# A transformer kernel on eight cores: measured prices and a table of turned-over choices in the plan that orders its work

## The chip, the cores and the metric

The kernel runs as one program on the eight cores of one Trainium2 chip. Two cores share one batch element: both compute its whole causal attention stack, and each finishes one half of the tokens. Each core has five engines that run side by side and wait for each other by semaphores: PE (TensorE, matmul), ACT (ScalarE), DVE (VectorE), POOL (GpSimd) and SP (SyncE, which issues nearly all DMAs). The metric is the device time of the slowest core, in microseconds; the time before is the median of three runs.

## The reference

The input has 4 batch elements of 1024 tokens and 128 features. Four parts follow each other, each with a residual and a layer norm after it:

- four causal attention layers with 16 heads of 8 features and a linear position bias, each followed by a 128-512-128 network with gelu (pre-norm, a layer norm at the end);
- a ternary network: `gelu(h2(gelu(h1(silu(w1 x) * (w2 x)))))`, then `w3`, with 512 hidden features;
- a differential attention over all 1024 keys, without a mask;
- a mixture of 8 experts with 512 hidden features, of which the best one is kept for each token.

```
for i in range(L):
    xn = layer_norm(x, ln1_w[i], ln1_b[i])
    x = x + mha(xn, mask, in_proj_w[i], in_proj_b[i], out_proj_w[i], out_proj_b[i])
    xn = layer_norm(x, ln2_w[i], ln2_b[i])
    h = jax.nn.gelu(xn @ ffn1_w[i].T + ffn1_b[i], approximate=False)
    x = x + (h @ ffn2_w[i].T + ffn2_b[i])
```

## The kernel before

**Tiling.** The 1024 tokens are eight tiles of 128, in three blocks of 4, 2 and 2 tiles. The 16 heads are four teams of four. A *unit* is one team's attention in one block of one layer; there are 48 causal units and 12 differential ones. Each unit computes its scores twice on PE: once by rows (task `score`, L1347, with causal masks at L1376), from which DVE takes the row maxima straight from PSUM (`maxima`, L1836 and L1830); and once turned (task `turned`, L1360), with the negated maxima fed in as extra rows, so that ACT only has to take an exp from PSUM (`exp`, L1698). PE then multiplies the probabilities with the values (task `values`, L1405).

**Half arrays.** A head's keys stand in 64 partitions, so a `score` or `turned` matmul uses 64 of PE's 128 rows. Each task fills one PSUM bank with matmuls of one half (method `Unit.half`). The plan may issue two such tasks of opposite halves as one step, a *pair*, whose matmuls the function `fill` interleaves; otherwise a bank is issued as a *single*. Seven banks go round among all tasks that need one; a bank is free again when its reader on DVE or ACT is done.

**The side work** of a block (class `Side`) runs between the units: transpose, output projection, norm, first network layer (`hidden`, L1459), gelu on ACT (L1655), second network layer (`ffn2`, L1467), norm, then queries, keys and values of the next layer. Each of these takes a bank too.

**What sets the order.** Nothing is ordered at run time. While the program is built, the class `Plan` plays the kernel through with a price for every task and a rank for each, and writes down one list for each engine; each engine then issues its list in that order and waits by semaphores. `TAIL` is added to a task's price before its followers may start, `HOP` is the way to another engine, `TABLE` a change of ACT's function table, `SWITCH` PE's change from one kind of work to another. On ACT, DVE, POOL and SP the ready task of the best rank goes first (`issue`). On PE (`issue_tensor`) a fill goes first when fewer than two banks are open for reading or a run of up to three fill steps has begun, else the best ranked other task; `next_fill` chooses between `score` and `turned`: a pair of one each where it can, else the kind with fewer open banks:

```
starved = self.open["score"] + self.open["turned"] < 2
if not (pick and (starved or 0 < self.fills < RUN)):
...
fewest = sorted(may, key=lambda w: self.open[w])
```

Of the kernel before, what the change touches and what calls it, by code (L numbers as in the profile page):

```python
# [13 lines left out]
P = 128  # L14
# [10 lines left out]
FF = 512  # L25
# [51 lines left out]
TAIL = {"PE": 0.12, "ACT": 0.07, "DVE": 0.06, "POOL": 0.05, "SP": 0.0}  # L77
SWITCH = 0.10
TABLE = 1.28
# [6 lines left out]

def act_cost(cols):
    return 0.11 + cols * 0.00083


def dve_cost(cols):
    return 0.07 + cols / 960
# [171 lines left out]

class Plan:
# [6 lines left out]
    def __init__(self):  # L272
        self.tasks, self.followers, self.order, self.bank, self.lodger = {}, {}, {}, {}, {}
        self.totals, self.totals_at, self.start = {}, {}, {}
        self.sequence = {"score": [], "turned": []}
# [17 lines left out]
    def run(self):  # L293
# [15 lines left out]
        while self.left:  # L309
            assert self.events, "no task can start"  # L310
            soonest = min(self.events)
            self.events.remove(soonest)
            now = max(now, soonest)
# [38 lines left out]
    def issue(self, engine, now):  # L352
# [3 lines left out]
        if not can:  # L356
            return False
        task = can[0]
# [50 lines left out]
    def next_fill(self, can, free):  # L409
# [17 lines left out]
        fewest = sorted(may, key=lambda w: self.open[w])  # L427
        for what in fewest:
# [15 lines left out]
def make_plan(units, sides):  # L444
# [13 lines left out]
    def norm(who, which, nt, after, rank=1, spread=True):  # L458

        for t in range(nt):  # L460
            add("DVE", ("stats", who, which, t), 0.28, after, rank, signals=(f"stats{chain_of(who)}",))
        add("DVE", ("moments", who, which), 0.16 * nt + 0.25, [("stats", who, which, t) for t in range(nt)], rank,
            signals=(f"moments{chain_of(who)}",) * nt + (f"var{chain_of(who)}",))
        add("POOL", ("root", who, which), 0.4 + 0.15 * nt, [("moments", who, which)], 0, signals=(f"rstd{chain_of(who)}",))
        for t in range(nt):
            add("DVE", ("norm", who, which, t), 0.34, [("root", who, which)], rank, signals=(f"xhat{chain_of(who)}",))
# [13 lines left out]
    for a in sides:  # L480
        k, c, nt, W = a.index, a.chain, a.nt, a.W
        behind = [("v", a.prev.index)] if a.prev and a.prev.project is not None else []
        if a.ffn is not None:
# [10 lines left out]
            item(("proj", k), 0.05 + 0.22 * nt, [("copy", k, "turn")] + weights, ("add", k, "proj"))  # L494
            add("DVE", ("add", k, "proj"), dve_cost(W) + 0.03, [("proj", k), ("bias", k)], 1, signals=("added",), frees=("proj", k))
# [11 lines left out]
            add("DVE", ("add", k, "ffn2"), dve_cost(W) + 0.03, [("ffn2", k, nt - 1), ("bias2", k)], 1, signals=("added",),  # L507
# [7 lines left out]
        if a.project is not None:  # L515
# [12 lines left out]
            item(("v", k), 0.05 + 0.22 * nt, [("copy", k, "turn2")], ("v_out", k))  # L528
# [5 lines left out]
            add("DVE", ("q_out", k), dve_cost(W) + 0.1, [("q", k)] + done, 1, signals=("added",), frees=("q", k))  # L534
            add("ACT", ("k_out", k), act_cost(W) + 0.09, [("k", k)] + done, 0, signals=("emptied",), frees=("k", k))
            old = [("values", u.index, len(u.groups) - 1) for u in of_block[CAUSAL, l - 2, NBLK - 1][-1:]] if l > 1 else []
            add("DVE", ("v_out", k), 2 * dve_cost(W // 2) + 0.06, [("v", k)] + old, 2, signals=("added",) * 2, frees=("v", k))
# [13 lines left out]
    def attend(u):  # L551
        n = u.index
        for i, b in enumerate(u.banks):
# [9 lines left out]
            add("PE", ("score", n, i), cols / 2400 + 0.04 * marks, needs, 9, signals=("ring_full",), takes=True,  # L563
# [7 lines left out]
        add("DVE", ("found", n), 0.22 + 0.1 * u.later, ready + was + before, 0, signals=("max_found",) * (1 + u.later))  # L571
# [5 lines left out]
        add("DVE", ("max_out", n), 0.2, [("turn_max", n)] + ([("max_rows", n - 2)] if n >= 2 else []), 0, signals=("ring_free",),  # L577
            frees=("turn_max", n))
        add("SP", ("max_rows", n), 0.6, [("max_out", n)] + ([("exp", n - TEAMS, len(u.st) - 1)] if u.later else []), 0, lands=2.1)
        for i, b in enumerate(u.st):  # L580
# [3 lines left out]
            add("PE", ("turned", n, i), u.seen(i) / 2400 + 0.04 * marks, [("max_rows", n)] + tern, 9, signals=("st_full",),  # L584
# [26 lines left out]
        add("DVE", ("copy_out", g), 0.15 + u.nt * 0.076, [("turn_out", g)] + [("normalise", b) for b in before], 2,  # L611
# [20 lines left out]
    for m in range(2):  # L632
        for i in range(FT):
            add("ACT", ("w_hi", m, i), act_cost(FF), late("later"), 8, signals=("w_hi",))
            add("POOL", ("w_lo", m, i), pool_cost(FF), [("w_hi", m, i)], 8, signals=("w_lo",))
    for h in range(2):
# [4 lines left out]
        for f in range(FT):  # L641
# [7 lines left out]
            add("ACT", ("mul_hi", h, f), act_cost(HALF), [("mul", h, f)] + pv, 1, signals=("mul_hi",))  # L649
            add("DVE", ("mul_lo", h, f), dve_cost(HALF) + 0.06, [("mul_hi", h, f)], 1, signals=("mul_lo",))  # L650
        for which, from_ in (("h1", "mul"), ("h2", "g1")):
            for f in range(FT):
                split = [("w_lo", int(which == "h2"), g) for g in range(FT)]
                item((which, h, f), 2.66, [(from_ + "_lo", h, g) for g in range(FT)] + split, ("g" + which[1], h, f), 3 + h)
                add("ACT", ("g" + which[1], h, f), act_cost(HALF) + 0.1, [(which, h, f)], 2, signals=("g" + which[1],),
                    frees=(which, h, f), table="gelu")
                if which == "h1":
                    add("ACT", ("g1_hi", h, f), act_cost(HALF), [("g1", h, f)], 1, signals=("g1_hi",))
                    add("DVE", ("g1_lo", h, f), dve_cost(HALF) + 0.06, [("g1_hi", h, f)], 1, signals=("g1_lo",))
        for i in range(2):  # L660
            item(("w3", h, i), 2.35, [("g2", h, f) for f in range(FT)], ("t_scale", h, i), 3)
            add("DVE", ("t_scale", h, i), dve_cost(2 * P) + 0.03, [("w3", h, i)], 1, signals=("t_scaled",), frees=("w3", h, i))
            add("DVE", ("t_add", h, i), dve_cost(2 * P) + 0.03, [("t_scale", h, i)], 1, signals=("t_sum",))
            for t in range(2 * i, 2 * i + 2):
                add("DVE", ("t_stats", h, t), 0.28, [("t_add", h, i)], 1, signals=("t_stats",))
        was = [("pk3", 0, i) for i in range(2)] if h else []
        moved = [("keys", 0, part) for part in range(3)] if h else []
        for i in range(2):
            mine = range(2 * i, 2 * i + 2)
            add("DVE", ("t_moments", h, i), 0.4, [("t_stats", h, t) for t in mine], 1, signals=("t_moments",) * 2 + ("t_var",))  # L670
# [1607 lines left out]
```

## Time and profile before

| | |
|---|---|
| time, median of 3 runs | 794.57 us (791.7 to 805.45) |
| span of the profiled execution, slowest core | 793.4 us |
| spans of the eight cores | 784.0 to 793.4 us |
| PE busy | 741.8 us, 93% |
| DVE busy | 609.8 us, 77% |
| ACT busy | 568.8 us, 72% |
| POOL busy | 209.2 us, 26% |

The profiled execution has no separate time beside its span; the span is 1.2 us below the median. Matmuls are pipelined, and the profile counts PE as busy whether one half of the array works or both. Where a wait is for several things, the profile names the one that came last in its records.

### The profile page before, as it was taken

How to read it: one execution, taken by the hardware profiler on the slowest of the kernel's cores; microseconds unless marked ns; L12 is line 12 of the kernel's file. 1: busy time of each engine (PE TensorE's matmuls, PEld its weight loads, DVE VectorE, ACT ScalarE, POOL GpSimd, SP SyncE). 2: the span in 40 equal slices, each digit the busy share in tenths (PEclk: the TensorE clock that was granted, in tenths of full speed). 3: DMA queues.
4: the chain of work that ended last, by engine and by line, in shares of the span. 5: the costliest groups of instructions: out<-in, count | busy, mean ns of one | idle time of the engine just before them, and what ended most of it. 6: DMA issues, size and time to landing. Idle time of an engine off the chain costs nothing.

```text
span 793.4 us, 20495 instructions; the slowest of 8 cores (784.0 to 793.4 us)
## 1 busy us (share of the span) xinstructions
PE 741.8 (93%) x8060; PEld 445.7 (56%) x8060; DVE 609.8 (77%) x1509; ACT 568.8 (72%) x1104; POOL 209.2 (26%) x325
## 2 busy tenths in 40 slices
PE   7899999999999999999999999988878998998996
PEld 6555455655545655655555555545746643343996
DVE  5799999999788798878998889844376769992443
ACT  3277988889877888887878877896353485569552
POOL 2232533414403312432331530231112321401000
PEclk9799999999999999999999999999998997899999
DMA  8454303100101210010310010020121120000000
GB/s 179 101 147 145 93 14 81 26 23 6 42 2 34 59 43 3 22 26 9 82 47 2 24 50 2 9 82 7 54 54 61 53 62 2 1 2 2 1 7 8
DMA packets 38558, 33.06 MB, mean 42 GB/s; under 512 B 6976, under 2 KB 33600, under 8 KB 38208
## 3 DMA queue, kind: packets, MB, share of 16 engines
q1 hardware_dynamic: 37600, 30.97, 14.4%
q8 instruction: 65, 1.06, 0.6%
q10 hardware_dynamic: 864, 0.79, 0.5%
q14 instruction: 29, 0.24, 0.1%
HBM read 16.23 MB, written 0.26 MB: 21 GB/s over the span
## 4 chain that ended last, share of the span: by engine, by line
PE 71%; DVE 12%; ACT 10%; issue 5%; DMA 1%; SPq 1%; POOL 0%; POOLq 0%; DVEq 0%; ACTq 0%
PE psum L1405 18%; PE psum L1347 10%; PE psum L1360 10%; DVE parts L1836 7%; ACT probs L1698 6%; PE psum L1467 4%; PE psum L1459 4%; PE psum L1376 4%; PE psum L1529 2%; PE psum L1430 2%; PE psum L1531 2%; PE psum L1530 2%; PE psum L1491 2%; PE psum L1611 2%; PE psum L1518 1%
## 5 line engine op out<-in xcount | busy, mean ns | idle before, releaser
L1698 ACT ACTIVATE probs<-psum 128x512 f32<-128x512 f32 (+1 forms) x736 | 375.4, 587 | 95.2 <-PE psum L1360 53.8
L1836 DVE TENSOR_REDUCE parts<-psum 128x4 f32<-128x512 f32 (+1 forms) x704 | 400.5, 618 | 35.3 <-PE psum L1347 23.5
L1405 PE MATMUL psum<-probs,v_aug 128*18 128x256 f32 (+3 forms) x2816 | 192.4, 387 | 7.7 <-ACT probs L1698 7.0
L1347 PE MATMUL psum<-k_buf,q_buf 64*128 64x512 bf16 (+3 forms) x896 | 190.3, 344 | 6.7 <-DVE parts L1836 3.3
L1360 PE MATMUL psum<-q_buf,k_buf 64*128 64x256 bf16 (+3 forms) x1408 | 188.2, 277 | 3.7 <-DVE parts L1836 2.5
L1376 PE MATMUL psum<-eye,later 64*128 64x128 bf16 (+1 forms) x1280 | 113.4, 208 | 0.0
L1347 PEld LDWEIGHTS psum<-k_buf,q_buf 64*128 64x128 bf16 x896 | 59.9, 95 | 86.1 <-DVE parts L1836 31.4
L1405 PEld LDWEIGHTS psum<-probs,v_aug 128*18 128x18 f32 x2816 | 65.2, 98 | 74.3 <-issue 21.6
L1360 PEld LDWEIGHTS psum<-q_buf,k_buf 64*128 64x128 bf16 x1408 | 72.5, 95 | 60.8 <-issue 19.0
L1376 PEld LDWEIGHTS psum<-eye,later 64*128 64x128 bf16 x1280 | 83.1, 96 | 21.5 <-issue 1.5
L1175 POOL CAST max_bf<-neg_max 128x8 bf16<-128x8 f32 (+1 forms) x60 | 11.9, 199 | 222.6 <-DVE neg_max L1846 206.6
L1211 POOL TENSOR_TENSOR o_rec<-o_sum,minus_one 128x16 f32<-128x16 f32 (+1 forms) x15 | 53.8, 3585 | 47.7 <-DVE o_sum L1871 47.5
L1830 DVE TENSOR_REDUCE parts<-psum 128x4 f32<-128x512 f32 (+1 forms) x96 | 52.6, 591 | 2.9 <-PE psum L1376 2.3
L1467 PE MATMUL psum<-f,hid 128*128 128x128 f32 x256 | 39.2, 299 | 5.0 <-ACT hid L1655 3.1
L1467 PEld LDWEIGHTS psum<-f,hid 128*128 128x128 f32 x256 | 33.5, 203 | 10.8 <-DVE parts L1836 7.4
L1802 ACT ACTIVATE k_buf<-psum,eb 128x256 f32<-128x256 f32 x64 | 24.7, 490 | 19.9 <-PE psum L1603 18.3
L1459 PE MATMUL psum<-xnT,f 128*128 128x256 f32 (+1 forms) x96 | 36.6, 487 | 0.5 <-ACT probs L1698 0.2
L1251 POOL TENSOR_TENSOR rstd<-var_eps,neg_half 128x2 f32<-128x2 f32 (+1 forms) x30 | 24.3, 810 | 37.7 <-DVE var_eps L1913 34.7
L1649 ACT ACTIVATE hid<-psum,lcols 128x256 f32<-128x256 f32 (+1 forms) x48 | 25.4, 550 | 7.0 <-PE psum L1459 6.3
L1871 DVE COPY o_sum<-psum 128x144 f32<-128x144 f32 (+1 forms) x28 | 9.6, 343 | 25.3 <-PE psum L1425 25.1
L2152 DVE TENSOR_TENSOR xhat<-psum,lrows 128x256 f32<-128x256 f32 x16 | 6.8, 424 | 27.5 <-PE psum L1611 27.5
L1214 POOL TENSOR_TENSOR attn<-o_sum,o_rec 128x128 f32<-128x128 f32 (+1 forms) x28 | 13.2, 471 | 52.8 <-DVE o_rec L1877 51.6
(197 smaller groups left out, 964.2 us busy)
## 6 DMA issues: line engine op xcount, KB each, us to landing
q_buf<-q_part SPq DMA_DIRECT2D x60, 64.0 KB, 2.1
k_buf<-k_part SPq DMA_DIRECT2D x30, 128.0 KB, 2.4
q_buf<-q_part SPq DMA_DIRECT2D x24, 128.0 KB, 2.4
k_buf<-k_part SPq DMA_DIRECT2D x48, 64.0 KB, 2.1
f<-in_layer_f SPq DMA_DIRECT2D x8, 256.0 KB, 3.3
th<-in_tern_h SPq DMA_DIRECT2D x2, 1024.0 KB, 8.5
f<-in_moe_w SPq DMA_DIRECT2D x8, 256.0 KB, 4.4
th<-in_moe_w SPq DMA_DIRECT2D x8, 256.0 KB, 3.4
```

Of the source, the lines that this page charges most:

```text
L1211: nc.gpsimd.tensor_tensor(o_rec[:, p, 0:nt], sums[:, :, :, HD], minus_one[:, 0:nt, :], ALU.pow).then_inc(A["o_step"], 1)
L1347: mm = nc.tensor.matmul(b[:, col:col + m], queries_of(u)[rows, pair, r * P:(r + 1) * P], k_buf[rows, u.layer % 2, pair, kb * HALF:kb * HAL ...
L1360: mm = nc.tensor.matmul(b[:, col:col + w], k_buf[rows, u.layer % 2, pair, j * P:(j + 1) * P], queries_of(u)[rows, pair, c0:u.W], start=beg ...
L1376: return nc.tensor.matmul(dst, later[rows, turned, part, :], ones, start=False, stop=ends)
L1405: mm = nc.tensor.matmul(bank(PV_BANK)[32 * h:32 * h + SUMS, c0:u.W], v_augs[u.layer % 2][:, j, u.team // 2 * TEAM + h, (HD + 1) * u.part:( ...
L1459: nc.tensor.matmul(dst[:, 0:a.W], f1[:, a.ffn, f * P:(f + 1) * P], turned_of(a), start=True, stop=True)\
L1467: mm = nc.tensor.matmul(dst[:, token_cols(t)], hids[a.chain][:, f, token_cols(t)], f2[:, a.ffn, f, :], start=f == 0, stop=f == FT - 1)
L1649: nc.scalar.activation(dst, src, ACT.Identity, bias=bias_, scale=scale_).then_inc(C["emptied"], 1)
L1698: nc.scalar.activation(probs[:, at % PROBS, 0:u.seen(i)], b, ACT.Exp).then_inc(A["exp_done"], 1)
L1802: nc.scalar.activation(experts_hidden(b, n)[:, f, :], src, ACT.Gelu_apprx_tanh, bias=eb1[:, n, f:f + 1])\
L1830: taken = nc.vector.tensor_reduce(parts[:, r, h:h + 3:2, c:c + m // P], b[:, 0:2 * m].rearrange("p (h c k) -> p h c k", h=2, k=P), op=ALU. ...
L1836: taken = nc.vector.tensor_reduce(parts[:, r, h, c:c + m // P], b[:, col:col + m].rearrange("p (c k) -> p c k", k=P), op=ALU.max, axis=AX.X)
```

## The change

Three things change, all in the plan. First, prices: `TAIL`, `TABLE`, `act_cost`, and the prices of some forty kinds of tasks get new numbers; a 512-column exp falls from 0.535 to 0.477 us and its tail on ACT rises from 0.07 to 0.12, a `stats` on DVE falls from 0.28 to 0.19, one layer-2 matmul group on PE rises from 0.95 to 0.97. Second, a class `Dice` makes numbers from a seed; the seed is read from the table `TURNS`, one entry for every 25 us of planned time, and a seed of 0 turns nothing over. Third, one in twenty of the plan's choices is turned over by it, at three places: on ACT, DVE, POOL and SP a ready task of another kind goes before the first ranked one; on PE "a fill first" becomes "other work first" or the reverse; and between `score` and `turned` the kind with more open banks goes first. While the list is made, the question is asked 2197 times and answered with yes 101 times (54 and 27 times on PE, 20 times on the others). Every task does what it did.

```diff
-TAIL = {"PE": 0.12, "ACT": 0.07, "DVE": 0.06, "POOL": 0.05, "SP": 0.0}
+TAIL = {"PE": 0.17, "ACT": 0.12, "DVE": 0.08, "POOL": 0.03, "SP": 0.0}
-TABLE = 1.28
+TABLE = 1.42
...
+STRETCH, FLIP = 25.0, 0.05
+TURNS = (13, 1, 58, 0, 21, 21, 23, 10, 51, 38, 2, 0, 17, 40, 0, 5, 34, 41, 1, 42, 11, 0, 8, 62, 35, 34, 2, 19)
 def act_cost(cols):
-    return 0.11 + cols * 0.00083
+    return 0.05 + cols / 1200
...
+class Dice:
+    def __init__(self, turns):
+        self.turns, self.stretch, self.turn, self.value = turns, -1, 0, 0
+    def turned_over(self, now):
+        stretch = int(now // STRETCH)
+        if stretch != self.stretch:
+            self.stretch, self.turn = stretch, self.turns[stretch] if stretch < len(self.turns) else 0
+            self.value = self.turn
+        if not self.turn:
+            return False
+        self.value = (self.value * 1103515245 + 12345) % 2 ** 31
+        return (self.value >> 8) < FLIP * 2 ** 23
...
+        others = [t for t in can if t[0] != can[0][0]]
+        if others and self.dice.turned_over(now):
+            can = others + [t for t in can if t[0] == can[0][0]]
         task = can[0]
...
         starved = self.open["score"] + self.open["turned"] < 2
+        if pick and self.dice.turned_over(now):
+            starved = not starved
...
         fewest = sorted(may, key=lambda w: self.open[w])
+        if len(may) == 2 and self.dice.turned_over(self.now):
+            fewest = fewest[::-1]
...
-            add("DVE", ("stats", who, which, t), 0.28, after, rank, signals=(f"stats{chain_of(who)}",))
+            add("DVE", ("stats", who, which, t), 0.19, after, rank, signals=(f"stats{chain_of(who)}",))
...
-                add("PE", ("ffn2", k, t), 0.95, [("gelu", k)] + ([("ffn2", k, t - 1)] if t else []), 0,
+                add("PE", ("ffn2", k, t), 0.97, [("gelu", k)] + ([("ffn2", k, t - 1)] if t else []), 0,
...
-            add("PE", ("score", n, i), cols / 2400 + 0.04 * marks, needs, 9, signals=("ring_full",), takes=True,
+            add("PE", ("score", n, i), cols / 2400 + 0.01 + 0.045 * marks, needs, 9, signals=("ring_full",), takes=True,
```

Lines of the changed kernel stand 31 further down where the engines issue: L1347 becomes L1378, L1360 L1391, L1376 L1407, L1405 L1436, L1467 L1498.

The first place is PE in layer 0, block 0, ahead of the first `ffn2` (L1467: `f` is its weight, `hid` the gelu's result). Before:

```order
L1347 MATMUL psum<-k_buf,q_buf 128x384
L1376 MATMUL psum<-eye,later 128x64 x2
L1347 MATMUL psum<-k_buf,q_buf 128x512 x3
L1467 MATMUL psum<-f,hid 128x128 x4
L1347 MATMUL psum<-k_buf,q_buf 128x512
```

The same place in the changed kernel:

```order
L1378 MATMUL psum<-k_buf,q_buf 128x384
L1407 MATMUL psum<-eye,later 128x64 x2
L1378 MATMUL psum<-k_buf,q_buf 128x512 x3
L1436 MATMUL psum<-probs,v_aug 18x256 x8
L1498 MATMUL psum<-f,hid 128x128 x4
L1378 MATMUL psum<-k_buf,q_buf 128x512 x2
```

A whole values step (L1436) now stands between the three score banks and `ffn2`.

The second place is PE in layer 2, block 0, where the values of the previous block's end and of this block (`probs`, `v_aug`) alternate with fills. Before, from the output projection (`wo`) on:

```order
L1446 MATMUL psum<-wo,xnT 128x128 x2
L1347 MATMUL psum<-k_buf,q_buf 128x512 x2
L1360 MATMUL psum<-q_buf,k_buf 128x128 x2
L1360 MATMUL psum<-q_buf,k_buf 128x384 x2
L1376 MATMUL psum<-eye,later 128x2x64 x4
L1347 MATMUL psum<-k_buf,q_buf 128x512
L1405 MATMUL psum<-probs,v_aug 18x512 x4
```

In the changed kernel, from the same kind of values step of this block on:

```order
L1436 MATMUL psum<-probs,v_aug 18x512 x4
L1391 MATMUL psum<-q_buf,k_buf 128x512 x2
L1407 MATMUL psum<-eye,later 128x64 x4
L1378 MATMUL psum<-k_buf,q_buf 128x512 x2
L1391 MATMUL psum<-q_buf,k_buf 128x128 x2
L1391 MATMUL psum<-q_buf,k_buf 128x384 x2
L1407 MATMUL psum<-eye,later 128x2x64 x4
L1436 MATMUL psum<-probs,v_aug 18x384 x4
```

Before, a run of five banks ends with one lone score bank ahead of the values; in the changed order the run here holds six banks, three pairs. Counted over PE's whole order, with the half of each bank taken from `Unit.half`: 300 runs of fills before and 284 after; 512 pairs and 448 singles before, 572 and 328 after; banks that have no partner of the other half in their run, 172 before and 148 after.

## Rows read from the trace of the kernel before

**Rows 1.** The page, part 1: busy us, share, instructions of each engine.
```profile
PE 741.8 (93%) x8060; PEld 445.7 (56%) x8060; DVE 609.8 (77%) x1509; ACT 568.8 (72%) x1104; POOL 209.2 (26%) x325
```
**Rows 2.** The cores: span and mean granted clock of TensorE.
```profile
core 4: 793.4 us, clock 0.965
...
core 6: 784.0 us, clock 0.980
```
**Rows 3.** Windows: stretch, length, busy us of each engine, clock, DMA share.
```profile
0.00:45.00 45.00, 37.84 (x296) 27.79 (x300) 30.83 (x89) 14.99 (x30) 10.71 (x36) 0.85 0.60 138
...
45.00:535.00 490.00, 473.26 (x6002) 267.52 (x5997) 426.22 (x1039) 408.16 (x786) 156.60 (x220) 0.99 0.15 42
...
535.00:628.00 93.00, 82.21 (x361) 56.81 (x361) 49.23 (x114) 39.78 (x65) 14.52 (x22) 0.94 0.12 37
...
652.00:735.00 83.00, 74.05 (x726) 29.99 (x726) 63.32 (x138) 56.29 (x113) 18.82 (x35) 0.88 0.01 2
```
**Rows 4.** Waits of PE, whole span: total us, times, longest.
```profile
PE psum L1405 <- ACT probs L1698: 7.0, 15, 1.6
...
PE psum L1529 <- DVE mul_lo L1989: 4.2, 2, 3.9
...
PE psum L1347 <- DVE parts L1836: 3.3, 14, 0.5
```
**Rows 5.** Timeline of PE, 299 to 301 us: start, duration, instruction, count.
```profile
299.35 0.39 PE L1347 MATMUL psum<-k_buf,q_buf 64*128 64x512 bf16 x2
299.58 0.38 PE L1360 MATMUL psum<-q_buf,k_buf 64*128 64x128 bf16 x4
...
299.91 0.38 PE L1347 MATMUL psum<-k_buf,q_buf 64*128 64x512 bf16 x1
300.21 1.05 PE L1405 MATMUL psum<-probs,v_aug 128*18 128x512 f32 x8
301.20 0.39 PE L1347 MATMUL psum<-k_buf,q_buf 64*128 64x512 bf16 x1
```
**Rows 6.** Timeline of ACT, four exps in a row.
```profile
50.28 2.07 ACT L1698 ACTIVATE probs<-psum 128x512 f32<-128x512 f32 x4 [0.46 <-PE psum L1376]
...
53.71 0.60 ACT L1705 ACTIVATE o_sb<-psum 128x512 f32<-128x512 f32 x1
```
**Rows 7.** Timeline of DVE, statistics of four tiles.
```profile
105.87 0.85 DVE L1904 BATCH_NORM_STATS2 stats<-x 128x6 f32<-128x128 f32 x4
```
**Rows 8.** Timeline of PE, a values step followed by a transpose.
```profile
446.50 1.05 PE L1405 MATMUL psum<-probs,v_aug 128*18 128x512 f32 x8
447.37 0.22 PE L1417 MATMUL psum<-identb,max_bf 128*16 128x128 bf16 x1
```
**Rows 9.** Timeline of PE, two singles next to each other.
```profile
347.64 0.38 PE L1347 MATMUL psum<-k_buf,q_buf 64*128 64x512 bf16 x2
```
**Rows 10.** Timeline of PE, layer 0: the first ffn2 and its wait.
```profile
97.84 1.13 PE L1467 MATMUL psum<-f,hid 128*128 128x128 f32 x8 [0.90 <-ACT hid L1655]
```
**Rows 11.** Timeline of PE, layer 1: a bank wait, then the first ffn2.
```profile
230.79 0.39 PE L1347 MATMUL psum<-k_buf,q_buf 64*128 64x512 bf16 x1 [0.21 <-DVE parts L1836]
232.71 1.35 PE L1467 MATMUL psum<-f,hid 128*128 128x128 f32 x8 [1.54 <-DVE parts L1836]
```
**Rows 12.** Timeline of ACT: the gelu for which that ffn2 waits.
```profile
230.66 1.91 ACT L1655 ACTIVATE hid<-hid 128x2048 f32<-128x2048 f32 x1
```
**Rows 13.** Groups by line, PE, 45 to 535: busy, mean ns, idle before.
```profile
L1467 PE MATMUL psum<-f,hid 128*128 128x128 f32 x240 | 37.1, 301 | 5.0 <-ACT hid L1655 3.1 <-DVE parts L1836 1.7
```
**Rows 14.** Windows of low clock in the causal stretch; columns as in 3.
```profile
233.40:236.70 3.30, 3.30 (x18) 2.54 (x17) 2.40 (x4) 1.82 (x3) 0.37 (x2) 0.51 0.02 5
267.60:271.00 3.40, 3.40 (x16) 3.40 (x17) 2.03 (x5) 2.15 (x4) 0.60 (x1) 0.50 0.00 0
```
**Rows 15.** Waits of all engines, 45 to 535; PE's weight loads for scores.
```profile
PEld psum L1347 <- DVE parts L1836: 20.7, 43, 0.8
```
**Rows 16.** Timeline of DVE, six reductions of a 512-column bank in a row.
```profile
100.95 3.68 DVE L1836 TENSOR_REDUCE parts<-psum 128x4 f32<-128x512 f32 x6 [0.55 <-PE psum L1347]
```

More of the change, by code:

```diff
@@ L460, in norm @@
         for t in range(nt):
-            add("DVE", ("stats", who, which, t), 0.28, after, rank, signals=(f"stats{chain_of(who)}",))
-        add("DVE", ("moments", who, which), 0.16 * nt + 0.25, [("stats", who, which, t) for t in range(nt)], rank,
+            add("DVE", ("stats", who, which, t), 0.19, after, rank, signals=(f"stats{chain_of(who)}",))
+        add("DVE", ("moments", who, which), 0.065 * nt + 0.22, [("stats", who, which, t) for t in range(nt)], rank,
             signals=(f"moments{chain_of(who)}",) * nt + (f"var{chain_of(who)}",))
@@ L465, in norm @@
         for t in range(nt):
[L466 removed]
+            add("DVE", ("norm", who, which, t), 0.255, [("root", who, which)], rank, signals=(f"xhat{chain_of(who)}",))
         return [("norm", who, which, t) for t in range(nt)]
@@ L570, in attend @@
         before = [("sum_up", n - TEAMS)] if u.later else []
-        add("DVE", ("found", n), 0.22 + 0.1 * u.later, ready + was + before, 0, signals=("max_found",) * (1 + u.later))
+        add("DVE", ("found", n), 0.12 + 0.17 * u.later, ready + was + before, 0, signals=("max_found",) * (1 + u.later))
         add("POOL", ("split", n), 0.45, [("found", n)] + ([("turn_max", n - 2)] if n >= 2 else []), 0,
@@ L610, in attend @@
         before = ([g - 2] if g < first + 2 else [g - 4] if g < first + 4 else [g - 2]) if g >= 2 and not u.first else []
-        add("DVE", ("copy_out", g), 0.15 + u.nt * 0.076, [("turn_out", g)] + [("normalise", b) for b in before], 2,
+        add("DVE", ("copy_out", g), 0.07 + u.nt * 0.074, [("turn_out", g)] + [("normalise", b) for b in before], 2,
             signals=("ring_free",), frees=("turn_out", g))
@@ L633, in make_plan @@
         for i in range(FT):
-            add("ACT", ("w_hi", m, i), act_cost(FF), late("later"), 8, signals=("w_hi",))
+            add("ACT", ("w_hi", m, i), act_cost(FF) + 0.04, late("later"), 8, signals=("w_hi",))
             add("POOL", ("w_lo", m, i), pool_cost(FF), [("w_hi", m, i)], 8, signals=("w_lo",))
@@ L653, in make_plan @@
                 split = [("w_lo", int(which == "h2"), g) for g in range(FT)]
-                item((which, h, f), 2.66, [(from_ + "_lo", h, g) for g in range(FT)] + split, ("g" + which[1], h, f), 3 + h)
+                item((which, h, f), 2.75, [(from_ + "_lo", h, g) for g in range(FT)] + split, ("g" + which[1], h, f), 3 + h)
                 add("ACT", ("g" + which[1], h, f), act_cost(HALF) + 0.1, [(which, h, f)], 2, signals=("g" + which[1],),
@@ L711, in own_norm @@
         for t in range(OWN):
-            add("DVE", ("m_stats", which, b, t), 0.28, after, 1, signals=("m_stats",))
-        add("DVE", ("m_moments", which, b), 0.16 * OWN + 0.25, [("m_stats", which, b, t) for t in range(OWN)], 1,
+            add("DVE", ("m_stats", which, b, t), 0.19, after, 1, signals=("m_stats",))
+        add("DVE", ("m_moments", which, b), 0.36, [("m_stats", which, b, t) for t in range(OWN)], 1,
             signals=("m_moments",) * OWN + ("m_var",))
@@ L716, in own_norm @@
         for t in range(OWN):
-            add("DVE", ("m_norm", which, b, t), 0.34, [("m_root", which, b)], 1, signals=("m_xhat",))
+            add("DVE", ("m_norm", which, b, t), 0.255, [("m_root", which, b)], 1, signals=("m_xhat",))
         return [("m_norm", which, b, t) for t in range(OWN)]
```

65 lines of the change are left out of this document (33 added, 32 removed).

## The prediction

> **What bounds the kernel now.** I read the profile from the whole to the single matmul. The page comes first: PE is busy for 741.8 of 793.4 us, DVE for 609.8, ACT for 568.8 [rows 1]. That says TensorE, but not where. The cores differ by 9.4 us, and the longer span goes with the lower granted clock, 0.965 against 0.980 [rows 2]; the clock therefore belongs in the sum.
>
> The view by windows cuts the span into stages [rows 3]. From 45 to 535 us, the four causal layers, PE is busy for 473.3 of 490 us, and DVE for 426.2 and ACT for 408.2 beside it. Before and after that stretch PE has the larger holes: 7.2 us in the first 45, 10.8 from 535 to 628 (the ternary network), 9.0 from 652 to 735. The waits name the later holes: the longest is 3.9 us for mul_lo [rows 4], a link of one dependent chain, and there the order of PE reads almost alike in both kernels. So I leave everything outside 45 to 535 at zero, and cover nothing there: what is lost in the chains stays lost.
>
> Inside 45 to 535 the visible idle is 490 - 473.3 = 16.7 us. A reader could stop here and say that an order can win 16.7 us at most. That is too quick, because busy is not the same as filled: score and turned-score matmuls use 64 rows, half the array, and two of them can run side by side. In [rows 5] one half-array bank stands alone between two other pieces of work: it starts at 299.91 and the next piece at 300.21. It takes 0.30 us; the two in the first row of that group free the array after 0.23. PE counts as busy in both.
>
> **The change part by part.** No instruction is added or removed. Prices are replaced and some choices turned over, and both only move instructions; the DMA issues on SP are the same ones in another order, so nothing is costed for them. The new prices agree with the trace: four exps take 2.07 us [rows 6], and with 0.60 for the last one's whole duration the first three take 0.49 each, near the new 0.477 and not the old 0.535; four BATCH_NORM_STATS2 take 0.85 [rows 7], 0.19 each after the last one's 0.28, where the old price was 0.28. So the new order is built on times that the chip keeps, which is the reason to expect that its placing holds. What it moves, I take from the two orders, counted over all of PE:
>
> (a) *Fewer changes of kind.* Runs of bank fills go from 300 to 284. Entering a run: the same values step is followed by a fill after 0.99 us (300.21 to 301.20 in [rows 5]) and by a transpose after 0.87 [rows 8], so 0.12. Leaving one: 0.30 - 0.23 = 0.07. 16 x 0.19 = 3.0 us. Below, 0, if PE would have waited there anyway.
>
> (b) *Fuller halves.* Pairs go from 512 to 572, and banks issued singly from 448 to 328. If each single had cost a pass of its own, 60 passes x 0.23 = 13.8 us would go. But two singles of opposite halves that stand next to each other already share the array: [rows 9] are two separate entries of the order, and together they last 0.38 us, as long as the lone one in [rows 5]. Counted run by run, the banks that have no partner in the other half go from 172 to 148, and 24 x 0.23 = 5.5 us is what is left. I take 8.3, a third of the way up from 5.5: a single with masks or several pieces is issued whole before its neighbour can begin, so not all neighbours share as in [rows 9].
>
> The Trainium skill (TensorE: Matmul & The Clock Gate, Part 3: Packing small matmuls — row/col tiling) says that matmuls on different row groups run at the same time, about 4 ns apart, and never overtake one another. By that rule most of the pairing was there already and this term is 5.5, the total 772.6; by the plan's own count it is 13.8 and 764.3. The trace agrees with the rule in [rows 9].
>
> (c) *The wait for gelu.* ffn2 stands in PE's order where its gelu is not done. PE idles 0.90 us at 97.84 [rows 10] and 1.54 at 232.71 [rows 11]; there the profile names DVE, but the gelu ran from 230.66 for 1.91, to 232.57 [rows 12]. In all, L1467 waits 5.0 us in these windows [rows 13], of which 3.1 + 1.5 = 4.6 are gelu. In the changed order the first has a values step of 0.99 ahead of it that was not there, longer than the 0.90. The side at 232.71 gets one more values step and two more turned banks. Gone: 4.6, below 2.3. Late next is the bank that DVE must free, 0.21 in [rows 11], which is in (d).
>
> (d) *The other waits of PE in 45 to 535:* 16.7 - 4.6 = 12.1 us, mostly for a bank that a reduction must free or for the exps of a values step [rows 4]. An order with true prices does not aim at them one by one, so I take half, 6.0, with 0 and 12.1 as ends.
>
> (e) *The clock.* From 233.4 to 236.7 it was granted at 0.51, level 1.2 GHz, with PE busy for all 3.3 us [rows 14]; PE had stood for 1.54 us just before [rows 11]. With (c) gone I let this one go: half of 3.3, 1.7 us. The one at 267.6 is left; ends 0 and 3.4.
>
> Sum: 3.0 + 8.3 + 4.6 + 6.0 + 1.7 = 23.6. The profiled span is 793.4 us, 1.2 below the median of the three runs, 794.57, so it stands for it: 793.4 - 23.6 = 769.8, forecast 770. All low ends: 0 + 5.5 + 2.3 = 7.8, 785.6. All high ends: 3.0 + 13.8 + 4.6 + 12.1 + 3.4 = 36.9, 756.5. The forecast's own range is 761 to 779.
>
> **The rivals.** *PE is full and only the overlap helps:* (a) and (b) at 3.0 + 5.5, every wait merely shifts to the next reduction or exp. For it: DVE is busy for 87% of the causal stretch. Against it: the gelu waits are waits for a thing the new order demonstrably covers. 785 us.
>
> *The prices carry over and the table does not.* The turned choices were picked for small differences in planned starts that a real run may not keep. Then (a) and (b) halve, (d) is 0, (c) and (e) stay: 1.5 + 4.2 + 4.6 + 1.7 = 12.0, 781 us. For it: a choice made from numbers has no local reason. Against it: the prices are near the rows.
>
> *Slower: pairs starve on banks.* A pair takes two of the seven banks at once; a single takes one. On PE the weight loads of L1347 already wait 20.7 us for reductions, 43 times [rows 15]. If each of the 60 added pairs waited one reduction longer, 0.60 us by [rows 16], that is 36 us; with (a) and (b) kept and the waits not improved, 793.4 + 36 - 11.3 = 818 us. It decides once more than about 40 of the 60 pairs wait so (23.6 / 0.60). Against it: a pair is chosen only when two banks are free in the plan, and DVE has 64 us unused in this stretch.
>
> *Better:* all high ends, 756 us.
>
> That the change does nothing is excluded: from the first layer on the orders of all engines differ.
>
> **How the numbers follow.** A measurement of this kernel can tell about 2%, which is 778.7 and 810.5 around 794.57. Forecast (761 to 779): 0.70. Table does not carry over (781): 0.12, a third of it under 778.7. PE full (785): 0.10. Better (756): 0.05. Slower (818): 0.03. Faster by over 2%: 0.70 + 0.05 + 0.04 = 0.79; within: 0.18; slower: 0.03. The range 758 to 785 leaves out the better case, half of the full-PE case, the slow one and the thin ends of the forecast, together a little under 0.2.
>
> **What would show it.** (a), (b): PE's busy time falls by about 11 us with the same 8060 matmuls. (c): L1467 waits under 1 us for L1655 in the causal stretch. (d): the stretch up to the last causal exp is some 20 us shorter, and the ternary, differential and expert stages keep their length within 2 us. (e): no low clock next to the 1.5 us wait of layer 1. Wrong: PE's busy time as before, or the weight loads of L1347 waiting far over 20.7 us for reductions (the starving rival), or the gain sitting after 535 us.

## The result, and the profile after

The changed kernel takes 0.9748 of the time before (95% interval 0.9704 to 0.9792): 774.5 us against the median of 794.57, faster by more than 2%. The profiled execution took 773.04 us, the other one that counts 772.45. Two of its four executions had cores at a lower granted clock (0.903 to 0.949); they lift its median to 780.25 and are left out of all ratios.

The page, part 1, of the changed kernel, beside [rows 1]:

```profile
PE 730.4 (95%) x8060; PEld 442.8 (57%) x8060; DVE 606.6 (79%) x1509; ACT 564.2 (73%) x1104; POOL 209.7 (27%) x325
```

The same 8060 matmuls keep PE busy for 11.4 us less. Part of that is the clock, as each page shows a slow core: on core 0, whose clock is equal in both, PE's busy time over the whole span falls by 6.9 us, from 734.5 to 727.6. The cores, beside [rows 2]:

```profile
core 0: 768.2 us, clock 0.977
...
core 4: 770.8 us, clock 0.973
```

Before, core 4 was the slowest at 0.965, with 793.4 us; core 0 ran at 0.977 and took 785.5. So the slowest cores differ by 22.6 us and the two core 0, whose clock is equal, by 17.3. That is the first thing to see: some 5 us of the 22.6 belong to the clock of one core. Core 4 by windows, beside [rows 3]; the second row ends where the last causal exp ends:

```profile
0.00:45.00 45.00, 39.02 (x268) 27.62 (x270) 29.58 (x87) 14.19 (x27) 11.08 (x36) 0.78 0.57 130
45.00:517.40 472.40, 465.88 (x6028) 265.50 (x6024) 424.99 (x1040) 405.69 (x787) 156.87 (x220) 1.00 0.17 44
517.40:610.00 92.60, 81.08 (x354) 56.74 (x355) 44.84 (x106) 40.57 (x67) 13.82 (x19) 0.94 0.12 38
630.00:713.00 83.00, 74.25 (x779) 31.35 (x777) 65.42 (x142) 58.60 (x120) 17.00 (x33) 0.96 0.03 7
```

Where the time went, by the ends of the same instructions on core 0 (timeline of ACT and DVE):

| end of | before | changed | gained so far |
|---|---|---|---|
| last exp of layer 0 | 163.2 | 159.9 | 3.3 |
| last exp of layer 1 | 288.2 | 280.6 | 7.6 |
| last exp of layer 2 | 414.7 | 402.0 | 12.7 |
| last exp of layer 3 | 532.7 | 514.9 | 17.8 |
| ternary network | 623.0 | 607.2 | 15.8 |
| last differential exp | 724.4 | 707.6 | 16.8 |
| span | 785.5 | 768.2 | 17.3 |

All of it comes in the causal stretch, 3.3 to 5.1 us a layer. On core 4 the causal stretch gives 17.5 too, and 3.4 more come between the ternary network and the last differential exp, where the low clock lasted 20.4 us before and 6.8 after (0.88 in [rows 3], 0.96 above).

The experiments are compared on cores whose clock stayed high through the causal stretch, by one row of the windows each, from 45 us to the last causal exp. Before and changed, core 0 both:

```profile
45.00:532.70 487.70, 471.28 (x6022) 265.79 (x6016) 427.51 (x1040) 408.97 (x787) 156.26 (x220) 1.00 0.16 43
45.00:514.90 469.90, 462.42 (x5998) 262.79 (x5996) 423.99 (x1039) 404.57 (x786) 156.57 (x220) 1.00 0.17 44
```

The first number is the length, the second PE's busy time; the rest is PE's idle time. Busy fell from 471.3 to 462.4, idle from 16.4 to 7.5: 8.9 us each. Core 1 of the changed kernel shows 463.10 of 470.10; so differences of 0.7 mean nothing here. Busy time also depends on how much work lies ahead of 45 us. Core 1 of the kernel before, with 21 matmuls fewer in the stretch than core 0, is busy for 470.4:

```profile
45.00:532.00 487.00, 470.35 (x6001) 264.98 (x5999) 426.75 (x1039) 408.42 (x786) 156.30 (x220) 1.00 0.15 42
```

The ffn2 line of the first two windows, beside [rows 13] (L1467 became L1498):

```profile
L1467 PE MATMUL psum<-f,hid 128*128 128x128 f32 x240 | 34.5, 287 | 5.1 <-ACT hid L1655 3.1 <-DVE parts L1836 1.9
```
```profile
L1498 PE MATMUL psum<-f,hid 128*128 128x128 f32 x240 | 34.5, 287 | 1.5 <-DVE parts L1867 0.7 <-ACT hid L1686 0.5
```

### The profile page after: what moved, and what is told of

Read it like the earlier page. It is cut to its first block, busy times and chain, and to the rows that moved or that the text cites. A ratio compares the mean times of both kernels' runs of the same rounds, so it can differ in the third digit from the quotient of the medians.

```text
span 770.7 us, 20581 instructions; the slowest of 8 cores (768.2 to 770.8 us)
## 1 busy us (share of the span) xinstructions
PE 730.4 (95%) x8060; PEld 442.8 (57%) x8060; DVE 606.6 (79%) x1509; ACT 564.2 (73%) x1104; POOL 209.7 (27%) x325
## 4 chain that ended last, share of the span: by engine, by line
PE 71%; DVE 16%; ACT 6%; issue 5%; DMA 1%; POOL 0%; SPq 0%; POOLq 0%; DVEq 0%; ACTq 0%
PE psum L1436 18%; PE psum L1378 11%; DVE parts L1867 9%; PE psum L1391 9%; ACT probs L1729 5%; PE psum L1407 4%; PE psum L1498 4%; PE psum L1490 4%; PE psum L1560 2%; PE psum L1522 2%; PE psum L1562 2%; PE psum L1461 2%; PE psum L1561 2%; PE psum L1642 2%; PE psum L1549 1%
## 5 line engine op out<-in xcount | busy, mean ns | idle before, releaser
L1436 PE MATMUL psum<-probs,v_aug 128*18 128x256 f32 (+3 forms) x2816 | 191.8, 386 | 5.6 <-ACT probs L1729 5.2
L1378 PE MATMUL psum<-k_buf,q_buf 64*128 64x512 bf16 (+3 forms) x896 | 189.6, 340 | 3.5 <-DVE parts L1867 1.5
L1391 PE MATMUL psum<-q_buf,k_buf 64*128 64x256 bf16 (+3 forms) x1408 | 186.6, 275 | 2.8 <-DVE parts L1867 1.6
L1407 PE MATMUL psum<-eye,later 64*128 64x128 bf16 (+1 forms) x1280 | 113.1, 208 | 0.0
L1378 PEld LDWEIGHTS psum<-k_buf,q_buf 64*128 64x128 bf16 x896 | 59.6, 94 | 83.3 <-DVE parts L1867 27.1
L1436 PEld LDWEIGHTS psum<-probs,v_aug 128*18 128x18 f32 x2816 | 64.8, 97 | 70.2 <-issue 22.7
L1391 PEld LDWEIGHTS psum<-q_buf,k_buf 64*128 64x128 bf16 x1408 | 72.2, 94 | 53.2 <-DVE parts L1867 14.9
L1407 PEld LDWEIGHTS psum<-eye,later 64*128 64x128 bf16 x1280 | 82.7, 96 | 20.4 <-issue 2.1
L1498 PE MATMUL psum<-f,hid 128*128 128x128 f32 x256 | 37.5, 291 | 1.5 <-DVE parts L1867 0.7
L1498 PEld LDWEIGHTS psum<-f,hid 128*128 128x128 f32 x256 | 31.9, 195 | 7.9 <-DVE parts L1867 4.3
L1951 DVE TENSOR_SCALAR xhat<-x,mv,rstd 128x128 f32<-128x128 f32 x72 | 21.7, 345 | 5.6 <-POOL rstd L1282 5.6
```

What stands on the lines that cost most here:

```text
L1378: mm = nc.tensor.matmul(b[:, col:col + m], queries_of(u)[rows, pair, r * P:(r + 1) * P], k_buf[rows, u.layer % 2, pair, kb * HALF:kb * HAL ...
L1391: mm = nc.tensor.matmul(b[:, col:col + w], k_buf[rows, u.layer % 2, pair, j * P:(j + 1) * P], queries_of(u)[rows, pair, c0:u.W], start=beg ...
L1407: return nc.tensor.matmul(dst, later[rows, turned, part, :], ones, start=False, stop=ends)
L1436: mm = nc.tensor.matmul(bank(PV_BANK)[32 * h:32 * h + SUMS, c0:u.W], v_augs[u.layer % 2][:, j, u.team // 2 * TEAM + h, (HD + 1) * u.part:( ...
L1498: mm = nc.tensor.matmul(dst[:, token_cols(t)], hids[a.chain][:, f, token_cols(t)], f2[:, a.ffn, f, :], start=f == 0, stop=f == FT - 1)
```

## The experiments

All times are ratios to the kernel before, of runs on the same chip.

**1. The prices alone.**

```diff
-TURNS = (13, 1, 58, 0, 21, 21, 23, 10, 51, 38, 2, 0, 17, ...
+TURNS = (0,) * 28
```

> The changed kernel with every number of the table at 0: the new prices alone. Counted over the order of PE: pairs 552 (before 512, changed 572), unmatched banks 160 (172, 148), runs of fills 294 (300, 284). Theory 'both halves of the change carry it': (a) 6 x 0.19 = 1.1 us and (b) between 12 x 0.23 = 2.8 and 40 x 0.23 = 9.2 come from the prices, with some of the waits; 780 to 787 us, 785 taken. Rival 'the prices do it all, the turned choices do not carry over to the chip': 771 to 774. Rival 'the table does it all': 791 to 794.

Measured 0.993 (0.9906 to 0.9954). Core 0, window and ffn2 line:

```profile
45.00:527.30 482.30, 470.36 (x5998) 266.02 (x5990) 423.11 (x1039) 404.55 (x785) 157.15 (x220) 1.00 0.16 43
```
```profile
L1498 PE MATMUL psum<-f,hid 128*128 128x128 f32 x240 | 34.7, 288 | 1.6 <-ACT hid L1686 1.0 <-DVE parts L1867 0.5
```

Both halves carry the gain, but unequally: 0.7% from the prices, 1.8% from the table on top of them. The prices do the whole of term (c): ffn2's idle is 1.6 of 5.1 us already. They leave busy as it was. The table then takes 7.9 us of busy and 4.5 of idle, with the same 5998 matmuls in the window.

**2. The table alone.** The diff of the change without its price lines, on the kernel before.

> The kernel before with the table and the code that reads it, at the old prices: as many choices are turned over, at other places than the ones the table was found for. Pairs 499 (before 512), unmatched banks 180 (172). Theory 'the table belongs to its prices': nothing gained, (b) back by 8 x 0.23 = 1.8 to 13 x 0.23 = 3.0 us and some waits more: 795 to 806, 800 taken. Rival 'turning choices over helps by itself': 780 to 787. Rival 'the table has no effect on the chip': 791 to 796.

Measured 1.016 (1.0142 to 1.0178), 804.2 us: 1.6% slower than before, as the first theory had it. On core 3 the causal stretch:

```profile
45.00:541.00 496.00, 477.00 (x6014) 268.49 (x6009) 431.36 (x1043) 407.63 (x786) 156.28 (x220) 1.00 0.15 41
```

**3. A quarter of the pairs issued one bank after the other.**

```diff
         plan.run()
+        pe, pairs = [], 0
+        for item in plan.order["PE"]:
+            if item[0] == "fill" and len(item) == 3:
+                pairs += 1
+                if pairs % 4 == 0:
+                    pe += [("fill", item[1]), ("fill", item[2])]
+                    continue
+            pe.append(item)
+        plan.order["PE"] = pe
```

> The changed kernel, in which every fourth pair of banks is issued as two single banks, one whole bank after the other: 143 of the 572 pairs. The two stand next to each other and use opposite halves of the array, so unmatched banks stay at 148. It tells the two ends of term (b) apart. 'Neighbours share already': the time stays at 771 to 774 and the busy time of PE at 730. 'A single is a pass of its own': 143 x 0.23 = 33 us, 804 us and PE busy for about 763. My value in the prediction, a third of the way: 11 us, 782.

Measured 0.9765 (0.974 to 0.9791): as the changed kernel. Core 2:

```profile
45.00:514.20 469.20, 462.09 (x5995) 263.16 (x5987) 423.70 (x1039) 404.31 (x785) 156.63 (x220) 1.00 0.16 44
```

Splitting 143 pairs costs nothing that can be seen. The count of pairs, the high end of term (b), is no price at all, and so my third of the way towards it was wrong. The timeline of PE shows why. At one place in layer 2 the order has two score banks with masks: 512 columns, two masks of 64 columns, then the other bank's 512 columns and two masks. First the changed kernel, which issues them in turns (core 0), then this one, which issues one bank whole ahead of the other (core 2):

```profile
338.30 0.39 PE L1378 MATMUL psum<-k_buf,q_buf 64*128 64x512 bf16 x2
338.52 0.22 PE L1407 MATMUL psum<-eye,later 64*128 64x64 bf16 x4
```
```profile
337.55 0.40 PE L1387 MATMUL psum<-k_buf,q_buf 64*128 64x512 bf16 x2
337.77 0.23 PE L1416 MATMUL psum<-eye,later 64*128 64x64 bf16 x4
```

They read alike. In the second one the masks of the first bank stand ahead of the other bank's 512 columns in the order, yet those columns start with the first bank's (both x2 lie within 0.40 us, and one lasts 0.39), 0.22 us before any mask. A matmul on one half of the array went past waiting ones of the other half.

**4. Each causal ffn2 two places earlier.**

```diff
         plan.run()
+        pe = plan.order["PE"]
+        for k in range(3, 14):
+            at = pe.index(("ffn2", k, 0))
+            pe.insert(at - 2, pe.pop(at))
```

> The changed kernel, in which each ffn2 of the sides 3 to 13 (eleven, those of the causal stretch) stands two places earlier in the order of PE, mostly ahead of one fill and one values step. In the trace of the changed kernel the gelu of ten of them ends after the start of that place, by 7.5 us in all (largest 1.55 for side 13, 1.02 for side 6). Theory 'a wait of PE for gelu costs its length', as term (c) has it: 771 + 7.5 = 778.5, with these waits seen on the ffn2 line. Rival 'PE is full of other waits and the time is made up at the next reduction': 771 to 773 with the same waits seen. Rival 'each wait also delays the chain behind it': 783 or more.

Measured 0.9921 (0.9893 to 0.9949), some 13 us over the changed kernel. Core 1: the window, the ffn2 line (L1502 here) and one wait:

```profile
45.00:525.00 480.00, 463.51 (x6001) 263.22 (x5995) 424.42 (x1039) 405.30 (x786) 156.60 (x220) 1.00 0.15 42
```
```profile
L1502 PE MATMUL psum<-f,hid 128*128 128x128 f32 x240 | 34.3, 286 | 8.6 <-ACT hid L1690 4.8 <-DVE parts L1871 2.7 <-DVE parts L1865 1.1
```
```profile
PE psum L1452 <- POOL max_bf L1212: 2.4, 3, 1.2
```

The ffn2 line idles 7.1 us more, where 7.5 was read off the trace; busy is the same within 0.4, and the stretch is 9.9 us longer than on core 1 of the changed kernel. Of the 7.1 us, 4.3 stand against gelu by name and 3.1 against the reductions that free ffn2's bank. So such a wait costs its whole length, and it delays other things: PE's wait for the maxima (L1452, 2.4 us) is 0.4 in the changed kernel. The rival "made up at the next reduction" falls, and the third one holds.

**5. Another table of the same kind.** `TURNS` with 28 numbers drawn by chance.

> The changed kernel with 28 other numbers of the same kind in the table, which nobody searched for. Pairs 539 (prices alone 552, changed 572), unmatched banks 152 (160, 148), runs of fills 298 (294, 284). The prices alone measured 0.993 of the time before. Theory 'what gains is the choice of these numbers, not that choices are turned over': as the prices alone or worse, 784 to 796 us, 789 taken. Rival 'turning over one in twenty choices gains by itself, whichever they are': 771 to 778.

Measured 1.001 (0.9983 to 1.0037): not even the gain of the prices is left. Core 0:

```profile
45.00:529.00 484.00, 469.49 (x5999) 266.69 (x5996) 421.43 (x1038) 405.56 (x787) 156.13 (x220) 1.00 0.16 43
```

In this one draw turning choices over gains nothing; the choice of the 28 numbers does. Its packing by count is no worse than the changed kernel's in this stretch (116 lone banks counted in its order, the changed kernel 120), and still busy stays at 469.5. So a count of lone banks in the order does not tell how full the halves are; term (b) below comes back to that.

**6. One price moved by 10 ns.**

```diff
 def act_cost(cols):
-    return 0.05 + cols / 1200
+    return 0.06 + cols / 1200
```

> The changed kernel with its own table and one price moved: an ACT step 0.06 + cols / 1200 in place of 0.05 + cols / 1200, 10 ns on about 1,100 instructions. Pairs fall to 533, unmatched banks rise to 158, runs of fills to 298. Theory 'the table holds for exactly the plan in which it was found, since each turned choice moves all later ones': the table's share of the gain is lost, 783 to 792 us, 787 taken. Rival 'the table improves plans of about these prices': 771 to 777.

Measured 0.9983 (0.9941 to 1.0025), some 793 us. Three of the four executions that count took 787.4 to 789.6 us, as expected, and the fourth 797.55; so the table's share of the gain is gone, and whether more went is not shown. One price moved by 10 ns was enough: the table holds for the plan in which it was found.

**7. Lone banks.** Ahead of a step of another kind, a pair is torn apart and one bank goes behind the step, where this makes two more lone banks.

```diff
+        pe[n - 1:n + 1] = [("fill", kept[0][1]), kept[1], ("fill", kept[0][2])]
```

> The changed kernel, in which 17 pairs of the causal stretch are torn apart: one bank stays ahead of a step of another kind and the other goes behind it, where neither finds a partner. Unmatched banks rise from 148 to 182, all else is as it was. It measures the price of an unmatched bank, 0.23 us in the prediction: 'each lone bank is a pass of 0.23': PE busy 7.8 us more than the changed kernel in the causal stretch, 773 + 8 = 781. Rival 'PE's time for a lone bank is hidden in waits that are there anyway': PE busy more, but 773 to 775. Rival 'the plan's count of pairs decides': 17 x 0.23 = 3.9 us, 777.

Measured 0.9786 (0.9716 to 0.9855). Core 1:

```profile
45.00:520.20 475.20, 467.78 (x6007) 264.98 (x6001) 425.05 (x1039) 405.38 (x786) 156.54 (x220) 1.00 0.16 43
```

Busy rises by 5.4 (by 4.7 against core 1 of the changed kernel), idle by less than 0.5. That is 0.14 to 0.16 us for each of the 34 lone banks; the prediction charged 0.23, and the 7.8 us and 781 that it led me to expect were missed. Nearest is the third theory: 17 torn pairs are 17 passes more, 3.9 us and 777. Two lone banks stand for one pass more, not two.

**8. A busier start.**

```diff
-SHORT_ZEROS_BEFORE = {("turn_max", 0): 16, ("turn_max", 1): 4}
+SHORT_ZEROS_BEFORE = {("turn_max", 0): 16, ("turn_max", 1): 4,
+    **{("fill", ("score", 0, i)): 2 for i in range(4, 10)}, **{("fill", ("score", 1, i)): 2 for i in range(4)}}
```

> The changed kernel with two more zero matmuls of 256 columns on 64 rows before each of the fills 4 to 9 of unit 0 and 0 to 3 of unit 1, where PE stands idle for 0.2 us between fills at 24 to 29 us: 20 more, some 2 us of PE. After this stretch the clock is granted at 0.51 for 17 us in the changed kernel. Theory 'idle PE lowers the clock there, and the low clock is on the path': the stretch from 28.7 to 45.8 keeps the high clock and ends up to 3.3 us earlier (17.5 us less the 14.2 for which DVE is busy in it), 770. Rival 'DVE bounds the start': high clock, time the same, 773. Rival 'the clock falls all the same': 773 to 775.

Measured 0.971 (0.9659 to 0.9762) against 0.9748 for the changed kernel; the median span of the eight cores goes from 770.6 to 767.4. The intervals overlap, so the time alone does not decide. The median spans are 765.1 to 767.6 us in the five executions that count here, 768.2 and 770.6 in the two of the changed kernel. Core 4, the changed kernel and then this one:

```profile
28.50:46.00 17.50, 16.52 (x123) 9.32 (x125) 14.20 (x36) 5.66 (x12) 3.35 (x8) 0.51 0.38 91
```
```profile
28.50:46.00 17.50, 16.19 (x169) 9.52 (x170) 16.44 (x40) 7.68 (x16) 3.85 (x11) 0.71 0.48 123
```

The granted clock in this stretch rises from 0.51 to 0.71, PE gets 169 matmuls through where it got 123, and DVE is busy for 16.44 where it was for 14.20. Unit 0's last exp ends 2.5 us earlier and the span of this core by 3.6. On this core the clock still falls, only later and for less long. Core 4 shows more than most: within the first 60 us the low clock lasts 13.7 to 20.5 us on the eight cores of the changed kernel (median 17.1) and 6.8 to 13.7 here (median 13.7). So the direction of the theory is borne out, its "keeps the high clock" is not, and its size, 3.3 us, is not settled by the times.

**9. More changes of kind.**

```diff
+            if (pe[n][0] not in ("fill", "values") and pe[n - 1][0] == "values" and pe[n - 2][0] == "fill" == pe[n - 3][0] and len(pe[n - 2]) == 3
...
+                pe[n - 2], pe[n - 1] = pe[n - 1], pe[n - 2]
+            elif (pe[n][0] == "values" and pe[n - 1][0] not in ("fill", "values") and pe[n + 1][0] == "fill" == pe[n + 2][0]
...
+                pe[n], pe[n + 1] = pe[n + 1], pe[n]
```

> The changed kernel, in which a values step that stands next to another step that is no fill changes places with a pair of banks beside it, at 54 places of the causal stretch: runs of fills rise from 284 to 338, pairs (572) and unmatched banks (148) stay. It measures the price of a change of kind, 0.19 us in term (a). 'Each run more costs 0.19': 54 x 0.19 = 10.3 us on PE's busy and idle time in the causal stretch, 783. Rival 'changes of kind cost nothing, PE would have waited': 773 to 775. Rival 'the moved steps also wait for exps and banks': idle time that the waits name rises by several us, 785 to 790.

Measured 0.9909 (0.9875 to 0.9943). Core 7:

```profile
45.00:526.40 481.40, 470.57 (x5987) 263.12 (x5979) 425.88 (x1037) 406.71 (x784) 156.58 (x220) 1.00 0.15 42
```

Busy rises by 8.2 and idle by 3.3; the time lies where the third theory had it. 8.2 / 54 = 0.15 us of busy time for a change of kind, against the 0.19 of term (a). The idle time stands ahead of the fills, which now wait until an exp has freed a bank: 1.7 us at the score banks and 1.5 at the turned ones, where the changed kernel has 0.2 on core 0 and 0.6 on core 1 for both.

**10 to 12. Three other tables**, each with the zero matmuls of experiment 8; `TURNS`, `STRETCH` and `FLIP` are replaced, in 11 `OPEN_TURNED` too.

> Another table, searched for on the same prices with stretches of 12.5 and one choice in ten, together with the zero matmuls of e8. Unmatched banks 140 (changed 148), runs 286 (284), pairs 563 (572). By the prices that the runs gave, 4 x 0.24 = 1.0 us less for unmatched banks and 0.4 more for runs, plus the 3 us of e8: 769. Rival 'a searched table holds or fails by waits that no count shows': anything from 766 to 780.

> A table searched for with four turned banks open at once in place of three, stretches of 12.5 and one choice in twenty, with the zero matmuls of e8. Unmatched banks 138, runs 276, pairs 573: 5 x 0.24 + 8 x 0.19 = 2.7 us less than the changed kernel, plus the 3 us of e8: 767. Rival 'the fourth open bank makes the reductions the bound': 772 to 785.

> The table of the changed kernel with eleven of its later numbers searched anew, with the zero matmuls of e8. Runs 284 and pairs 572 as in the changed kernel, unmatched banks 156: 4 x 0.24 = 1.0 us more, the waits fewer in the search; 768 to 770. Rival 'the new numbers lose what the old had': 774 to 785.

Measured: 10: 0.9775 (0.9733 to 0.9817); 11: 0.978 (0.9651 to 0.9909). Neither can be told from the changed kernel, the 769 and 767 us that I expected are missed, and fewer lone banks by count (140 and 138 over the whole order, 148 in the changed kernel) did not show in the time. Of 12 one execution counts, 769.25 us with cores of 762.2 to 767.5, too few for a ratio. Its core 4:

```profile
45.00:512.50 467.50, 462.19 (x5973) 263.10 (x5969) 421.71 (x1035) 403.36 (x783) 155.65 (x218) 1.00 0.16 44
```

It may be the fastest of all, which stays open; the best with an interval is experiment 8.

## Why the prediction came out, step by step

The total was close: 770 against 773 for the profiled execution, and inside the range. The steps are less good than the total. Lone banks and runs "in the stretch" are counted here in PE's order from the first values step of the third unit to the last causal fill.

**(a), missed by size.** 3.0 stood for 16 changes of kind at 0.19. I had counted the whole order of PE; in the causal stretch runs go from 234 to 223, which is 11, and experiment 9 gives 0.15 each: 1.7 us, an estimate.

**(b), the step that failed.** 8.3 us stood for fuller halves. The mechanism that I gave the high end for (a single issued whole before its neighbour can begin) is refuted by experiment 3. At the low end I charged a pass for each of 24 lone banks; two of them make one (experiment 7), and counted within the causal stretch lone banks go from 124 to 120 only. By that count the term would be 4 x 0.16 = 0.6 us.

The rule of the Trainium skill that I weighed (TensorE: Matmul & The Clock Gate, Part 3: Packing small matmuls — row/col tiling) is borne out where it says that matmuls on different row groups run at the same time: two of 512 columns lie within 0.40 us in experiment 3. That they never overtake one another does not agree with the rows of that experiment, and the rows decide.

Busy time fell all the same, by 8.9 us on core 0. Of these, 24 matmuls lie ahead of 45 us in the changed kernel (6022 and 5998); by the two cores of the kernel before, 21 of them make 471.28 - 470.35 = 0.9 us, so 24 make 1.1. With 1.7 for (a), 6.1 us are left. All other matmuls of the stretch stay as they are (263.0 us before, 263.5 changed), so these lie in the fills. The score and turned matmuls alone (the view by windows, for tile q_buf; PE, then weight loads), with the prices alone and then changed, core 0:

```profile
45.00:527.30 482.30, 207.76 (x1854) 89.22 (x1854) 1.00 0.16 43
```
```profile
45.00:514.90 469.90, 202.36 (x1854) 87.69 (x1853) 1.00 0.17 44
```

The same 1854 matmuls take 5.4 us less. With the table of experiment 5, whose count of lone banks is lower, as many take 209.96. The starts of the fills tell more. In the changed kernel, what follows two matmuls of 512 columns side by side starts no sooner than 0.215 us after them. If every fill matmul is taken to stream for its columns at that rate, the causal stretch holds these times in us, an estimate from the starts and columns in the traces:

| | before (core 1) | prices alone (core 0) | changed (core 0) |
|---|---|---|---|
| one half alone streams | 56.5 | 54.5 | 47.0 |
| both halves stream | 116.9 | 117.8 | 121.5 |
| neither, inside a run of fills | 13.2 | 11.1 | 10.7 |

So the halves did become fuller. From the prices alone to the changed kernel, with the same columns, streaming takes 3.8 us less; from before some 4.7, after 0.2 for the columns that differ. Experiment 7 reads the same way: its 34 lone banks raise the first row from 47.6 to 54.7 on core 1. Experiment 9 leaves the rows nearly as they are (48.2 and 120.8), so this does not count (a) twice. The term was real and about half of what I said. What failed is its measure: banks counted in the order do not tell when both halves have work. That 4.7 is near my low end, 5.5, is luck, as that came from the count.

What is left open is **about 1.4 us** of busy time, and which wait let one half run alone. One view points at a place. PE's weight loads for score and turned banks stand idle with the release "issue"; core 0 before, the prices alone and changed, 45 us to the last causal exp (total us, times, longest):

```profile
PEld psum L1347 <- issue: 17.8, 51, 0.8
...
PEld psum L1360 <- issue: 12.3, 40, 0.8
```
```profile
PEld psum L1378 <- issue: 21.3, 55, 0.8
...
PEld psum L1391 <- issue: 9.9, 32, 0.4
```
```profile
PEld psum L1378 <- issue: 15.1, 42, 0.8
...
PEld psum L1391 <- issue: 8.4, 27, 0.8
```

That is 30.1, 31.2 and 23.5 us, and PE's busy time was 471.3, 470.4 and 462.4. My reading is that the table removed short stops of one half while the other went on, which count as busy; stops of both halves inside a run change by 0.4 us only from the prices alone to the changed kernel (last row of the table). No run here takes these stops away alone, so this is argued and not shown.

**(c), right, a little smaller.** Forecast 4.6, measured 5.1 - 1.5 = 3.6 on core 0. "Under 1 us for gelu in the causal stretch" holds by name (0.5). Experiment 1 adds that the prices did it, experiment 4 that such a wait costs more than its length when it comes back.

**(d), right in size.** The other idle time went from 16.4 - 5.1 = 11.3 to 7.5 - 1.5 = 6.0: 5.3 gone where 6.0 was taken. The table did most of it: with the prices alone it is 11.9 - 1.6 = 10.3. That half of it would go was a choice between two ends, so the nearness is luck.

**(e), missed.** The low clocks at 233 and 267 us [rows 14] did go on core 4, as I had said of the first, but the one from 28.8 us lasts 17.1 us in place of 13.7, and a new one has come in the causal stretch, 3.4 us long, on six of the eight cores. Core 4:

```profile
96.80:100.20 3.40, 3.40 (x28) 2.11 (x18) 1.58 (x4) 2.98 (x5) 0.73 (x3) 0.54 1.00 221
```

Core 0 had no low clock in its causal stretch before and has none after. Yet before the change it has the same wait of ffn2 as core 4 had ahead of its low clock [rows 11]:

```profile
233.85 1.13 PE L1467 MATMUL psum<-f,hid 128*128 128x128 f32 x8 [1.54 <-DVE parts L1836]
```

So the wait alone does not bring the low clock, and that step of the prediction is refuted; what brings it stays open. On core 4 the causal stretch has 3.4 us of low clock in place of 6.8, but the first 60 us have 20.5 in place of 13.7, and unit 0's last exp ends 1.8 us later. I had read a term off one core that the typical core does not have.

**Outside the stretch.** On core 0 the three later stages change by +2.0, -1.0 and -0.5 us, as said. On core 4, the slowest before, the differential stage is 3.4 us shorter, with 13.6 us less of low clock in it; the prediction had it at zero.

So the causal terms were 5.8 us too large (23.6 against 17.8 on core 0: 1.7, 4.7, 3.6 and 5.3 for (a) to (d), 1.1 of work ahead of the stretch, the rest open), and some 5 us more came on the slowest core, whose clock was lower before, that no term held. The nearness of the total is partly luck. So is that of the sign for (a) and (b), PE's busy time down by about 11 us: 11.4 by the pages, but 6.9 on core 0 over the whole span.

**The rivals.** "The table does not carry over" is refuted for this plan by experiment 1; experiments 5 and 6 show how narrowly it holds. "Pairs starve on banks" did not happen: core 4, beside [rows 15]:

```profile
PEld psum L1378 <- DVE parts L1867: 19.7, 43, 1.7
```

"PE is full, every wait merely shifts" (785) is refuted by the idle time, which halved.

## What to carry to other kernels

Price a packing gain by tearing it apart on the chip, and read from the starts in a trace when both halves run: counts of pairs and lone banks over the whole program became 8.3 us, the same count within the stretch 0.6, and by the starts it was some 4.7. Read the clock of every core first, and build the sum on a core whose clock is the same before and after; otherwise terms of one core's clock pass for terms of the change. A table of choices found by search belongs to one plan: 10 ns on one price, or other numbers, and its gain is gone, so it has to be searched for last and again after every edit.

## What the runs showed of the hardware

Three things were not expected. Matmuls on the two halves of the array do not keep the order in which they are issued: in experiment 3 a 512-column matmul started 0.22 us ahead of the masks that stand before it in the order, and 143 pairs issued bank after bank cost no time. Idle gaps of up to 0.22 us between fills at 24 to 29 us were followed on core 4 by 17 us at 0.51 of the granted clock, level 1.2 GHz; with some 2 us of matmuls on zeros in those gaps the stretch had 0.71, and the core's span was 3.6 us shorter. And the same idle time of 1.54 us ahead of ffn2 was followed by a low clock on core 4 and by none on core 0 of one execution.
